# Who copies the turned local probabilities of a tile's own keys out of PSUM: ScalarE, or VectorE in some of the tiles

### Which function is being tuned?

```python
local = (kpos >= qpos - LW + 1) & (kpos <= qpos)
I = jnp.where(local[None], jnp.inf, I)
I = jnp.where(causal[None], -jnp.inf, I)
_, idx = jax.lax.top_k(I, kk)                       # 96 keys for each query
...
scores = (einsum('bhld,bhlkd->bhlk', q_c, k_c) + einsum('bhld,blkd->bhlk', q_r, key_r)) * scale
attn = jax.nn.softmax(scores.astype(jnp.float32), axis=-1)
out = jnp.einsum('bhlk,bhlkd->bhld', attn, v)
```

### Which lines change?

Where `spread_by_dve(b, i)` holds, the copy of bank 1 to PLT2 goes from ScalarE to VectorE, with a signal of its own (`pt2_sb`), and TensorE waits for both signals. That is 10 tiles of 16, and two copies in each. For group 0 VectorE's copy stands ahead of the maximum of group 1; for group 1 it stands ahead of the transposes of the queries.

```diff
# TensorE
                         if g == 1:
                             pe.wait_ge(pt_sb.sem, pt_sb.at(b, 2 * i + 1))
+                            pe.wait_ge(pt2_sb.sem, pt2_sb.at(b, 2 * i + 1))
...
                     def local_out(g):
                         pe.wait_ge(pt_sb.sem, pt_sb.at(b, 2 * i + g + 1))
+                        pe.wait_ge(pt2_sb.sem, pt2_sb.at(b, 2 * i + g + 1))
...
# ScalarE
-                        A(PLT1[0:W0, :, :].rearrange("p a c -> p (a c)"), bank[0][0:W0, :], ACT.Copy)
-                        A(PLT2[:, :, :].rearrange("p a c -> p (a c)"), bank[1][:, :], ACT.Copy).then_inc(pt_sb.sem, pt_sb.up())
+                        A(PLT1[0:W0, :, :].rearrange("p a c -> p (a c)"), bank[0][0:W0, :], ACT.Copy).then_inc(pt_sb.sem, pt_sb.up())
+                        if not spread_by_dve(b, i):
+                            A(PLT2[:, :, :].rearrange("p a c -> p (a c)"), bank[1][:, :], ACT.Copy).then_inc(pt2_sb.sem, pt2_sb.up())
...
# VectorE
+                    def own_keys(g):
+                        dve.wait_ge(pt_ps.sem, pt_ps.at(b, 2 * i + g + 1))
+                        if g == 0 and i >= 1:
+                            dve.wait_ge(lt_ps.sem, lt_ps.at(b, 2 * i))
+                        if g == 1:
+                            dve.wait_ge(lt_ps.sem, lt_ps.at(b, 2 * i + 1))
+                        CP(PLT2[:, :, :].rearrange("p a c -> p (a c)"), bank[1][:, :]).then_inc(pt2_sb.sem, pt2_sb.up())
+
+                    if spread_by_dve(b, i):
+                        own_keys(0)
                     local_max(1)
                     if i >= 1:
                         merge_c(b, i - 1)
                     yield
 
+                    if spread_by_dve(b, i):
+                        own_keys(1)
                     yield
```

More of the change, by code:

```diff
@@ L318, in build @@
         pt_ps = signal("local_probs_t_in_psum", 2 * NT)
+        pt2_sb = signal("local_probs_t_of_own_tile_in_sbuf", 2 * NT)
         pt_sb = signal("local_probs_t_in_sbuf", 2 * NT)
```

### What did one profiled run look like?

One profiled execution on the slowest core, in us unless ns is written; L12 is line 12 of the kernel. 1 busy time (PEld: TensorE's weight loads), 2 busy tenths in 40 slices (PEclk: granted clock), 3 DMA queues, 4 the chain that ended last, 5 costly groups with the idle time before them and its releaser, 6 DMA issues.

```text
span 1401.1 us, 29222 instructions
## 1 busy us (share of the span) xinstructions
PE 891.7 (64%) x11808; PEld 538.8 (38%) x11808; DVE 995.9 (71%) x2294; ACT 561.5 (40%) x1259; POOL 84.2 (6%) x56
## 2 busy tenths in 40 slices
PE   4655756786467587787457586787457576471554
PEld 2433535454234254454224254454324254240122
DVE  5456563567699987576699987566699986344985
ACT  3232332555643332565642332555643331455310
POOL 0000000020000000020000000020000000030630
PEclk8656767699768789699768789688767788686897
DMA  4110010311222210311223210311232210302410
GB/s 144 32 39 18 25 40 11 69 36 36 71 75 77 69 32 18 69 36 35 71 76 77 68 32 18 62 36 36 72 75 77 69 32 10 68 1 62 118 63 8
DMA packets 84823, 72.20 MB, mean 52 GB/s; under 512 B 24528, under 2 KB 63440, under 8 KB 84496
## 3 DMA queue, kind: packets, MB, share of 16 engines
q1 hardware_dynamic: 84688, 70.34, 19.2%
HBM read 66.51 MB, written 3.80 MB: 50 GB/s over the span
## 4 chain that ended last, share of the span: by engine, by line
DVE 36%; PE 26%; issue 14%; ACT 11%; DMA 8%; SPq 4%; POOL 0%; DVEq 0%; POOLq 0%; ACTq 0%
PE bank L720 6%; DVE SG L1739 5%; DMA big<-comb_rows 3%; PE bank L547 3%; SPq L484 3%; PE bank L752 2%; DVE Y L1832 2%; DVE XP L1752 2%; PE bank L878 2%; ACT relu_s L1031 2%; DVE CV L1752 2%; DVE bank L1739 1%; DMA RB<-rows_bounce 1%; DVE ml L1472 1%; DVE big L1727 1%
## 5 line engine op out<-in xcount | busy, mean ns | idle before, releaser
L720 PE MATMUL bank<-onehot,tparts 128*32 128x256 bf16 x3840 | 136.9, 303 | 56.7 <-DVE onehot L1518 54.0
L720 PEld LDWEIGHTS bank<-onehot,tparts 128*32 128x32 bf16 x3840 | 111.2, 106 | 91.2 <-issue 81.2
L878 PE MATMUL bank<-XP,CO 128*128 128x512 f32 x128 | 82.7, 780 | 57.8 <-DVE XP L1750 33.3
L1739 DVE TENSOR_TENSOR_SCAN SG<-big 128x512 f32<-128x512 f32 x96 | 111.7, 1204 | 0.9
L1220 ACT ACTIVATE big<-DEL,Aneg 128x512 f32<-128x512 f32 x96 | 63.8, 715 | 100.8 <-DVE SG L1739 94.9
L878 PE MATMUL bank<-CV,CO 128*128 128x512 f32 x128 | 79.2, 750 | 34.8 <-DVE CV L1752 22.8
L1031 ACT ACTIVATE relu_s<-bank,nml 128x192 f32<-128x192 f32 (+1 forms) x128 | 52.8, 425 | 110.4 <-DVE nml L1477 110.4
L1472 DVE TENSOR_REDUCE ml<-bank 128x2 f32<-128x384 f32 (+1 forms) x64 | 33.7, 568 | 65.6 <-PE bank L655 34.9
L752 PE MATMUL bank<-GT,QBD 128*32 128x32 f32 x3072 | 56.2, 208 | 33.3 <-DVE G L1527 23.4
L1518 DVE TENSOR_SCALAR onehot<-ib,CO 128x1024 bf16<-128x1024 f16 x160 | 69.9, 480 | 10.3 <-PE bank L720 8.6
L1084 ACT ACTIVATE GT<-bank 128x256 f32<-128x256 f32 x64 | 24.5, 383 | 129.7 <-PE bank L720 129.6
(11 more groups left out here) (307 smaller groups left out, 1979.2 us busy)
## 6 DMA issues: line engine op xcount, KB each, us to landing
BC<-bc_rows SPq DMA_DIRECT2D x128, 256.0 KB, 4.2
ib<-idx_rows SPq DMA_DIRECT2D x64, 256.0 KB, 4.0
big<-comb_rows SPq DMA_DIRECT2D x8, 1024.0 KB, 9.9
rows_bounce<-RO SPq DMA_DIRECT2D x256, 8.5 KB
W<-w SPq DMA_DIRECT2D x1, 2818.0 KB, 15.3
RB<-rows_bounce SPq DMA_DIRECT2D x16, 136.0 KB, 2.1
X<-x SPq DMA_DIRECT2D x4, 256.0 KB, 2.8
out<-CV SPq DMA_DIRECT2D x4, 256.0 KB, 2.3
```

The costliest lines, as they stand in the source:

```text
L720: m = mm(bank[2 + c % 2][32 * bb:32 * bb + 32, 256 * kind:256 * kind + 256], tparts[:, kt, part, 32 * kind:32 * kind + 32], onehot[:, n % ...
L878: mm(bank[5 + j][:, :], ident, hC[(n - 1) % 2][:, j, :], start=(n == 1), stop=(n == DS)).then_inc(ysum.sem, ysum.up())
L1739: m = dve.tensor_tensor_scan(state, decay, dBu[:, n % 2, j, :], 0.0, ALU.mult, ALU.add)
```

### How fast was the old version?

| | |
|---|---|
| median of 3 executions | 1407.15 us (1401.17 to 1414.5) |
| profiled execution, its own time | 1402.87 us |
| its span | 1401.1 us |
| VectorE (DVE) busy | 995.9 us, 71% |
| TensorE (PE) busy | 891.7 us, 64% |
| ScalarE (ACT) busy | 561.5 us, 40% |
| chain that ended last | DVE 36%, PE 26%, issue 14%, ACT 11%, DMA 8% |
| copies to PLT2 (L1048, ACT) | 32 of 580 ns |

### What happened to the run time?

New time over old: 1.0083, so slower.

The changed kernel takes 1417.82 us (median of 5, 1416.78 to 1421.18) against 1406.99 us before: a ratio of 1.0083, 95% interval 1.0051 to 1.0115, or 7 to 16 us slower. One execution of 1419.44 us, of the kernel that changes rows 1 to 3 alone, was a slow one and is left out of its ratio. The profiled execution took 1419.03 us with a span of 1416.2 us.

What follows compares the result with a forecast made beforehand. It took row 0's chain to the picks, and VectorE in rows 1 to 3, as the limits. 1407 plus row 0's 5.7 us, taken a little down because the profiled execution stood at 1402.9, gave 1411.5 us, range 1403.5 to 1420.

Steps and rivals of the forecast that it cites:

- this order: Row 0, group 1: VectorE's copy, waiting for the turn, goes ahead of query transposes and spread; tile 0's first pick 1.5 us later.
- The copy in rows 1 to 3 fits into idle time: Rows 1 to 3: VectorE idled there 2.75 us in tile 1, 5.6 in tile 0; effect 0 within 2 us.
- Group 0 costs nothing: Row 0, copy of group 0: VectorE sat idle long enough there, so no loss was counted.
- Each tile's first pick starts later: Row 0, tiles 0 to 3: first picks move later by 1.5, 0.8, some 0.4 and about 3 us.
- the pick at 206.11: Row 0, tile 3: old start of the first pick, forecast to move to 209.3, about 3 us later.
- The prediction's own terms: Row 0, tile 3: turn ends about 4 us after 200.48, then 0.7 + 3.9 + 0.45 to the pick, given as 209.3.
- Row 0 loses 5.7 us: Row 0: the later first picks of its four tiles add up, 1.5 + 0.8 + 0.4 + 3 = 5.7 us.
- ScalarE, relieved of 20 copies, frees the woven stream: Woven stream: 1 us freed in each of six tiles, giving about 1407 us, not slower; no separate chance given.

### Why was the prediction right, and where its sizes were off?

**The main cause.** The time went up 7 to 16 us because, in row 0, VectorE's copy of group 1 stands ahead of the query transposes and the spread (its copying of the turned queries into QBD). The copy has to wait for the turn, in which TensorE transposes the probabilities into PSUM. VectorE works in order, so 3.9 us of work that used to be hidden behind ScalarE and TensorE now starts only when the turn is done, and the first picks wait for its one-hots. With the copy moved behind the spread in row 0, and VectorE still making all 20 copies, the kernel took 1402.72 us against 1403.83 (ratio 0.9995, 0.9971 to 1.002); with the change in row 0 alone it took 1417.84. The order costs in two ways: VectorE stands still until the turn is done, and its copy runs ahead of the spread. With the wait alone put into the old kernel, and no copy moved, the first picks came 2.6 us later in all and the time rose 4.5 us (1 to 8); with wait and copy, in row 0 alone, they came 5.0 us later and it rose 12.4 (8 to 17). The second signal between the engines is no rival: a kernel that has it everywhere, with only the copies of rows 1 to 3 moved, took 1404.2 us (ratio 0.998).

The prediction named this order as the cause. It forecast 1411.5 us with a range of 1403.5 to 1420, and 1417.82 was measured: the forecast rise was 4.5 us over 1407, the measured one 7 to 16, so the cause was right, and the size was less than half of the 11.7 us that the ratio gives.

**The copy in rows 1 to 3 fits into idle time: right.** With the change in these rows alone, 1404.2 us against 1403.83 (ratio 0.998, 0.9955 to 1.0004, or -6 to +1 us).

**Group 0 costs nothing: right.** VectorE's copy of group 0 stayed in place when the order of group 1 was undone, and no loss was left.

**Each tile's first pick starts later (1.5, 0.8, 0.4 and 3 us were forecast): right in tiles 0 to 2, too large in tile 3.** Distances from the start of the maximum of group 1 to the first pick in row 0, in us, read from the traces:

| tile | before | second reading of the same row 0 | changed | row 0 alone changed | later by | forecast |
|---|---|---|---|---|---|---|
| 0 | 8.89 | 8.85 | 10.43 | 10.45 | 1.6 | 1.5 |
| 1 | 9.20 | 9.15 | 9.31 | 10.18 | 1.0 | 0.8 |
| 2 | 9.63 | 9.58 | 10.17 | 10.16 | 0.6 | 0.4 |
| 3 | 6.91 | 8.33 | 10.17 | 10.16 | 1.8 | 3 |

The second reading comes from the kernel that changes rows 1 to 3 alone; "later by" compares it with the kernel that changes row 0 alone. The four make 5.0 us, near the 5.7 forecast. Tile 3 (forecast 3 us) was mis-sized by mixing two clocks: the pick at 206.11 came from an execution in which that turn took 1.03 us and the picks ran at a granted clock of 0.99, while the turn's end had been estimated from tile 0, where the turn took 1.91. With the turns at 1.9 us on both sides the difference is 1.8; with 1.03 us on both sides (tile 3 alone changed, 9.32 against 6.91) it is 2.4. The prediction's own terms, added, even give 200.48 + 4 + 0.7 + 3.9 + 0.45 = 209.5 and not 209.3, so 3.4 us. The kernel with tile 3 alone changed measured +0.4 us, -3 to +4, so 3 us cannot be excluded, but nothing points to it.

**The step that failed is the sum: "Row 0 loses 5.7 us".** The change in row 0 alone cost 12.4 us, 8 to 17, so what lies behind the first pick was left out: the sum put it at nothing. That 1417.82 us still lies inside the range is owed to the width of the range. A part of the rest can be read in row 0. With the wait ahead of them, the picks also ran at a lower clock. Busy time and granted clock of the pick stretches of tiles 1, 2 and 3, first in the kernel before, then with row 0 alone changed (stretch, its length, PE busy, PEld, DVE, ACT, POOL, PEclk, DMA share, GB/s):

```profile
105.85:116.50 10.65, 8.27 (x198) 5.96 (x198) 5.77 (x13) 2.76 (x8) 0.00 (x0) 0.82 0.01 3
155.21:167.31 12.10, 10.38 (x294) 8.33 (x294) 7.63 (x17) 3.18 (x8) 0.00 (x0) 0.91 0.01 3
206.04:219.11 13.07, 10.98 (x385) 10.18 (x385) 9.22 (x20) 1.54 (x4) 0.00 (x0) 0.99 0.02 4
```

```profile
108.87:120.20 11.33, 8.94 (x197) 6.41 (x198) 6.81 (x16) 2.30 (x6) 0.00 (x0) 0.77 0.01 3
158.98:171.43 12.45, 10.73 (x292) 8.81 (x293) 8.67 (x20) 2.51 (x6) 0.00 (x0) 0.88 0.01 3
213.59:227.35 13.76, 12.10 (x384) 11.37 (x385) 10.26 (x23) 1.54 (x4) 0.00 (x0) 0.89 0.02 4
```

The first pick of tile 1, with row 0 alone changed:

```profile
108.87 2.75 PE L727 MATMUL bank<-onehot,tparts 128*32 128x256 bf16 x48 [2.55 <-DVE onehot L1538]
```

Tiles 1 and 2 became 0.7 and 0.35 us longer at 0.77 and 0.88 of full clock instead of 0.82 and 0.91: in tile 1 TensorE had been idle 2.55 us before the first pick, where the kernel before had no such gap. Against the second reading of the old row 0 (10.76 us in tile 1, at 0.81, and 12.26 in tile 2, at 0.89) they are 0.6 and 0.2 us longer. (Tile 3 is no evidence: in two kernels that leave it alone its picks took 14.2 to 14.3 us.) That makes 5.0 + 0.8 to 1.0, some 6 us. By the Trainium skill ("TensorE: Matmul & The Clock Gate", Part 1), "the default state is throttled, and activity releases the throttle"; tile 1 agrees in direction, with 0.77 after 2.55 us of idle and 0.82 without.

The length of row 0 bears the 6 us out. From the start to the first store of the router weights, which closes this part, it took 265.31 and 267.56 us in the two kernels that leave row 0 alone, 272.83 and 273.78 in the two that change all of it, and 260.56 with the copy behind the spread: 5 to 8 us more with the change. That is one profiled execution of each, and such lengths scatter: with the copy behind the spread row 0 was 5 to 7 us shorter than with no change, and the whole kernel was no faster.

**What stays open.** Some 6 of the 12 us are not placed, 2 at the low end of the interval. In part they go along with a lower clock in the rows behind. The three stretches between the stores of the router weights, in the kernel before and in the one with row 0 alone changed:

```profile
265.31:580.09 314.78, 215.94 (x2947) 131.25 (x2946) 249.04 (x564) 140.36 (x315) 11.13 (x9) 0.81 0.21 54
580.09:895.82 315.73, 213.28 (x2947) 128.62 (x2946) 248.83 (x563) 140.22 (x315) 11.12 (x9) 0.82 0.21 53
895.82:1210.51 314.69, 211.76 (x2895) 127.30 (x2895) 237.77 (x512) 132.14 (x294) 10.54 (x8) 0.77 0.20 53
```

```profile
272.83:593.33 320.50, 220.22 (x2947) 132.32 (x2946) 248.95 (x563) 140.58 (x315) 11.13 (x9) 0.79 0.19 53
593.33:917.86 324.53, 224.18 (x2947) 134.84 (x2946) 249.22 (x563) 140.22 (x315) 11.13 (x9) 0.78 0.20 51
917.86:1230.35 312.49, 209.90 (x2895) 126.28 (x2895) 237.72 (x512) 132.13 (x294) 10.53 (x8) 0.79 0.21 53
```

These rows run the same instructions in both kernels, but for the second signal; VectorE and ScalarE are busy for equally long. In the first two stretches TensorE is busy 4.3 and 10.9 us longer, and they are 5.7 and 8.8 us longer; the third, where the clock is higher than before, is 2.2 us shorter. But this profiled execution was the slowest of its kernel (1424.26 us against a median of 1417.84), and the kernel before varies by 17 us by itself (1395.46 to 1412.74), slower where its clock is lower. A fairer comparison is between the three kernels that run the same program behind row 0: with the full change those rows took 1142.4 us in an execution near its median, with the change in rows 1 to 3 alone 1136.9, and with the copy behind the spread 1138.4, so 4 to 5.5 us less. Averaged over all executions the mean clock was 0.777 before and 0.768 with row 0 changed; by the slope among the executions of before (4.4 us for 0.01) that is about 4 us. That is a correlation: no run changed the clock alone, so whether the late picks lower it in the rows behind is not shown.

**The way not to end slower, "ScalarE, relieved of 20 copies, frees the woven stream" by 6 us: fell.** With the order mended and all 20 copies on VectorE the kernel stays at 0.9995 of before, -4 to +3 us.

### What carries over to other kernels?

When a copy goes to a less loaded engine, ask where in that engine's order its wait falls: here one that blocks 3.9 us of independent work cost more than came of the 0.58 us copy it takes off the other engine. Put it behind the work that does not need it; here that alone turned +0.83% into no difference. When a sum takes one end of a distance from one stretch and the other end from another, compare the granted clock and the duration of the same turn in both first.

### What did the runs show of the hardware?

The same 128x512 fp32 copy out of PSUM took VectorE 0.691 us and ScalarE 0.580. The Trainium skill ("VectorE: DVE Perf Modes", "The TRN2 errata — SBUF-src ops pay a fixed extra latency per instruction") has 120 + 512 cycles at 0.96 GHz for VectorE and 172 + 512 at 1.2 GHz for ScalarE, estimates of 0.658 and 0.570; the traces agree with the order and lie 5% and 2% above. The two engines copied from two PSUM banks at the same moment (both from 55.39) without slowing each other: ScalarE's part took 0.59 us then and 0.59 when alone (54.61, in the kernel before).
